# A vision tower's step order and its waits, replaced as a whole

### Which function is being tuned?

```python
h = _L0_tok_ref(x, L0_tok_W)
h = h + _L0_attn_ref(_layernorm(h), ...)
h = h + _L0_ffn_ref(_layernorm(h), ...)
h = h + _L1_attn_ref(_layernorm(h), ...)
h = h + _L1_ffn_ref(_layernorm(h), ...)

def _L1_attn_ref(input_states, ...):
    proj = jnp.einsum('bsd,ed->bse', input_states, in_proj_w)
    hidden, gate = jnp.split(proj.transpose(0, 2, 1), 2, axis=1)
    ...
    h = silu(h + conv_b[None, :, None])
    ssm_p = jnp.einsum('bis,ei->bse', h, x_proj_w)
    ts, Bm, Cm = jnp.split(ssm_p, [R, R + N], axis=-1)
    dt = jax.nn.softplus(jnp.einsum('bsr,ir->bsi', ts, dt_proj_w) + dt_proj_b)
    ...
    dA = jnp.exp(A[None, :, None, :] * dt[:, :, :, None])
    dBu = dt[:, :, :, None] * Bm[:, None, :, :] * h[:, :, :, None]

    def step(state, xs):
        dA_t, dBu_t, C_t = xs
        state = dA_t * state + dBu_t
        y = jnp.einsum('bin,bn->bi', state, C_t)
        return (state, y)
    ...
    y = (y + h * D[None, :, None]) * silu(gate)
    ...
    return jnp.einsum('bis,di->bsd', y, out_proj_w)
```

### Which lines change?

All lists of `AT` are replaced, so that steps stand in another order on the engines and banks are dealt out again. No step is added or taken away. Waits are added where the new order needs them; `last_of` picks the latest of several steps, whichever order they stand in. Each number is a step's place in the global order. Of the lists some shorter ones are shown. In a list of `front` the first entry is the load of patches. In a list of `mixer` the first entries are those of the three channel blocks (four each: projection, tap or raw copy, convolution, silu), then x-projection, copy and save, and then for each block the projection, its softplus, and in stages 1 and 3 a fix of the last step; in a list of `gate` projection and silu alternate.

```diff
@@ AT = dict( @@
...
-    front02=[82, 143, 149, 158, 162, 176, 188, 201, 203, 209, 214, 215, 222, 249, 250, 253, 271, 273, 275, 285, 309, 326, 343, 346, 379, 351, 381, 363, 383, 394, 401, 404, 414, 418, 419, 435, 441, 450, 456],
-    front13=[662, 831, 875, 912, 961, 967, 994, 1006, 1133, 1138, 1145, 1154, 1161, 1175, 1191, 1203, 1213, 1224, 1228, 1237, 1243, 1250, 1264, 1292, 1265, 1305, 1274, 1307, 1312, 1329, 1338, 1342, 1354, 1367, 1371, 1383, 1393],
...
-    mixer0=[233, 236, 242, 246, 228, 244, 245, 254, 232, 235, 247, 256, 257, 259, 290, 262, 267, 283, 287, 457, 486],
-    gate0=[237, 243, 305, 328, 461, 574],
-    mixer1=[515, 519, 540, 572, 523, 534, 573, 581, 542, 557, 616, 630, 643, 655, 656, 665, 672, 678, 711, 755, 798, 884, 893, 925],
-    gate1=[1031, 1040, 1047, 1074, 1053, 1078],
-    mixer2=[892, 908, 935, 985, 906, 947, 965, 987, 919, 955, 977, 992, 1008, 1014, 1033, 1099, 1108, 1219, 1261, 1364, 1395],
-    rows2=[1068, 1072, 1093, 1125, 1129, 1183, 1188, 1239],
-    gate2=[1347, 1362, 1381, 1434, 1485, 1497],
-    mixer3=[1397, 1408, 1418, 1441, 1411, 1423, 1458, 1479, 1445, 1461, 1473, 1493, 1506, 1517, 1521, 1518, 1535, 1550, 1519, 1552, 1576, 1553, 1557, 1633],
-    gate3=[1708, 1751, 1742, 1752, 1785, 1814],
...
+    front02=[132, 158, 160, 177, 179, 182, 183, 185, 206, 226, 243, 250, 251, 267, 268, 269, 275, 276, 282, 283, 302, 312, 313, 331, 338, 332, 339, 333, 340, 361, 366, 368, 369, 376, 378, 389, 391, 395, 428],
+    front13=[511, 823, 844, 847, 927, 973, 974, 1024, 1153, 1154, 1166, 1167, 1178, 1189, 1198, 1199, 1209, 1210, 1231, 1244, 1247, 1248, 1257, 1275, 1265, 1276, 1266, 1277, 1289, 1293, 1294, 1297, 1313, 1324, 1333, 1387, 1388],
...
+    mixer0=[231, 236, 241, 254, 229, 237, 242, 255, 230, 235, 245, 256, 258, 259, 260, 272, 273, 274, 279, 288, 289],
+    gate0=[233, 238, 234, 239, 411, 535],
+    mixer1=[452, 453, 517, 521, 471, 472, 518, 522, 481, 491, 552, 582, 595, 596, 597, 614, 619, 650, 620, 621, 651, 803, 804, 890],
+    gate1=[1021, 1054, 1046, 1055, 1047, 1056],
+    mixer2=[888, 889, 923, 987, 905, 907, 961, 989, 906, 918, 975, 990, 1012, 1017, 1114, 1078, 1107, 1148, 1149, 1150, 1151],
+    rows2=[1122, 1126, 1127, 1128, 1129, 1130, 1136, 1137],
+    gate2=[1338, 1355, 1351, 1363, 1360, 1366],
+    mixer3=[1398, 1406, 1408, 1419, 1399, 1407, 1444, 1466, 1436, 1443, 1458, 1467, 1485, 1486, 1499, 1498, 1539, 1545, 1525, 1540, 1546, 1541, 1542, 1603],
+    gate3=[1679, 1707, 1704, 1709, 1710, 1711],
...
@@ -353,6 +353,10 @@
                 key = (*key, PAIRS[key[1]][1] - 1)
             return sems[name], count[SHARED.get(name, name)][name, *key] * (16 if name in DMA_STEPS else 1)
+        def last_of(*steps):
+
+            return max((done(*step) for step in steps), key=lambda w: w[1])
+
         def x_ready(g, p):
             return x_loaded[p % 2], 16 * (1 + 2 * g + p // 2)
@@ -363,7 +367,7 @@
         def tables_read():
-            return [done("qw", 1, 2), done("m", J - 2), done("arow", J * NR - 1), done("brow", J * NR - 1), done("rate0")]
+            return [done("qw", 1, 2), done("qtot"), done("m", J - 2), done("arow", J * NR - 1), done("brow", J * NR - 1), done("rate0")]
         def emptied(*key):
@@ -653,6 +657,7 @@
                 elif name == "ratepick":
                     ready(name)
                     pe.wait_ge(rates_loaded, W_RATES)
+                    pe.wait_ge(ident_loaded, 16)
                     pe.transpose(ps(name)[:, 0:N], rpick, ident[0:N, 0:N]).then_inc(sems[name], 1)
                 elif name == "rategather":
                     ready(name)
@@ -683,6 +688,7 @@
                     pe.wait_ge(*done("turn1", g, p))
                     if g == 0 and p == 0:
                         pe.wait_ge(begun[2], W_FFN)
+                        pe.wait_ge(*done("amask", NH - 1))
                     for j in range(a, b):
                         for r in range(NR):
                             c0 = ((j - a) * NR + r) * TT
@@ -713,6 +719,8 @@
                     w = (b - a) * TT
                     ready(name, g, p, k)
                     pe.wait_ge(*done("turn2", g, p))
+                    if g == p == k == 0:
+                        pe.wait_ge(*done("consts"))
                     for m in range(2):
                         hc = 2 * k + m
                         for e in range(2):
@@ -946,8 +954,9 @@
                     if g and name == "turn1":
                         s = 2 * (g - 1) + p // 2
-                        act.wait_ge(*done("ginp", s, IC - 1))
-                        act.wait_ge(*done(projection(s + (p == 1)), s + (p == 1), IC - 1))
+                        act.wait_ge(*last_of(*(("ginp", s, c) for c in range(IC))))
+                        for r in range(s, s + 1 + (p == 1)):
+                            act.wait_ge(*last_of(*((projection(r), r, c) for c in range(IC))))
                     act.wait_ge(*done(f"tr{name[4]}", g, p))
                     act.activation(xT[0:DH, :, a * TT:b * TT], ps(f"tr{name[4]}", g, p)[0:DH, 0:2 * w].rearrange("p (e w) -> p e w", e=2), ACT.Copy).then_inc(sems[name], 1)
                 elif name in ("minus1", "minus2", "minus3"):
@@ -979,6 +988,8 @@
                     if (s, c) == (0, 0):
                         act.wait_ge(begun[3], W_MIXER)
                     act.wait_ge(*done("inp", s, c))
+                    if (s, c) == (0, 0):
+                        act.wait_ge(*done("rategather"))
                     if s >= 2:
                         act.wait_ge(*done("gated", s - 2, c))
                     src = ps("inp", s, c)
@@ -1014,7 +1025,9 @@
                     act.wait_ge(*done("tsm", s))
                     if s:
                         act.wait_ge(*done("save", s - 1))
-                        act.wait_ge(*done("dtp", s - 1, IC - 1))
+                        act.wait_ge(*last_of(*(("dtp", s - 1, c) for c in range(IC))))
+                    if s == 1:
+                        act.wait_ge(*last_of(*(("spread", n) for n in range(ROWS))))
                     act.activation(tsT[:, 0:width(s)], ps("tsm", s)[0:PROWS, 0:width(s)], ACT.Identity, bias=ident[0:PROWS, R:R + 1]).then_inc(sems[name], 1)
                 elif name == "brow0":
@@ -1083,6 +1096,7 @@
                     g, p = key
                     a, b = PAIRS[p]
                     act.wait_ge(*done("qt", g, p))
+                    act.wait_ge(*(done("fi", g - 1, b - 1) if g else done("sc", NG - 1, 2)))
                     pb = ps("qt", g, p)[0:DH].bitcast(BF16)[:, 0:4 * TT].rearrange("p (e w) -> p e w", e=2)
                     act.activation(qT[:, :, a * TT:b * TT], pb[:, :, 0:(b - a) * TT], ACT.Copy).then_inc(sems[name], 1)
                 elif name == "sgl":
@@ -1093,6 +1107,8 @@
                         act.wait_ge(*done("square", g, j - 2))
                     elif g:
                         act.wait_ge(*done("square", g - 1, J - 1 - j))
+                    else:
+                        act.wait_ge(*done("ao", NG - 1, 1 + j))
                     act.activation(sgl[:, j % 2, :], ps("fi", g, j, 1)[0:TT, :], ACT.Silu, scale=one(SC, j, small_b)).then_inc(sems[name], 1)
                 elif name == "square":
                     g, j = key
@@ -1118,6 +1134,10 @@
                     act.wait_ge(*done("q2t", g, p))
                     if p >= 2:
                         act.wait_ge(*done("out", g, p - 2))
+                    elif g:
+                        act.wait_ge(*done("out", g - 1, p + 2))
+                    if g == 0:
+                        act.wait_ge(*done("tok", NG - 1, 3))
                     act.activation(q2T[:, p % 2, 0:w], ps("q2t", g, p).bitcast(BF16)[:, 0:w], ACT.Copy).then_inc(sems[name], 1)
@@ -1185,6 +1205,7 @@
                                                  ALU.mult, ALU.add).then_inc(sems[name], 1)
                 elif name == "ratediag":
                     dve.wait_ge(rates_loaded, W_RATES)
+                    dve.wait_ge(*done("x0tok"))
                     dve.wait_ge(*done("ratepick"))
                     dve.tensor_tensor(rdiag, ps("ratepick")[:, 0:N].unsqueeze(1).to_broadcast([128, UNITS, N]), rlog.unsqueeze(2).to_broadcast([128, UNITS, N]),
                                       ALU.mult).then_inc(sems[name], 1)
@@ -1226,6 +1247,8 @@
                     g, p = key
                     a, b = PAIRS[p]
                     dve.wait_ge(*done(f"stats{name[4]}", g, p))
+                    if g and name == "aggr1":
+                        dve.wait_ge(*done(normed(3, g - 1, p), g - 1, p))
                     of = stats_b if name == "aggr4" else stats
                     if name == "aggr4" and (g, p) in SPREAD_G:
                         dve.wait_ge(*done("gps", g, p))
@@ -1338,6 +1361,8 @@
                     g, p = key
                     dve.wait_ge(*done("aggr4", g, p))
+                    if g:
+                        dve.wait_ge(*done("rinv4", g - 1, p))
```

(58 more changed lines are left out.)

34 lines of the change are left out of this document (6 added, 28 removed).

### What did one profiled run look like?

How to read it: one execution, slowest core, us unless ns; L and a number is a source line. 1 busy time by engine, 2 the same in 40 slices (tenths; PEclk the granted TensorE clock), 3 DMA queues, 4 the chain that set the end, 5 groups by cost and what they waited for, 6 DMA issues and landing times. The chain is left out here.

```text
span 464.3 us, 7834 instructions; the slowest of 8 cores (449.2 to 464.3 us)
## 1 busy us (share of the span) xinstructions
PE 399.0 (86%) x2379; PEld 328.4 (71%) x2379; DVE 366.5 (79%) x719; ACT 353.5 (76%) x795; POOL 315.8 (68%) x427
## 2 busy tenths in 40 slices
PE   6799999999799999979999889799975767466774
PEld 6789999776698787969757778677743645245544
DVE  0264461676799999868999999999984899999987
ACT  0245433459799899969989959999887699998875
POOL 0000021005678998969998989989995988999963
PEclk9999999999799999989999979999996697957978
DMA  7994040006960000993003991000028800000002
GB/s 205 268 211 126 1 114 6 1 0 171 247 205 0 1 0 9 191 225 89 1 2 78 260 247 58 0 1 1 1 65 190 226 1 0 1 1 1 15 17 74
DMA packets 18267, 38.44 MB, mean 83 GB/s; under 512 B 3649, under 2 KB 13537, under 8 KB 18130
## 3 DMA queue, kind: packets, MB, share of 16 engines
q1 hardware_dynamic: 16498, 37.73, 32.5%
q10 hardware_dynamic: 1728, 0.21, 0.4%
HBM read 36.53 MB, written 1.40 MB: 82 GB/s over the span
## 5 line engine op out<-in xcount | busy, mean ns | idle before, releaser
L1493 POOL TENSOR_TENSOR ssm_mem<-ssm_mem 128x448 f32<-128x448 f32 (+1 forms) x192 | 178.5, 948 | 25.2 <-DVE ssm_mem L1317 14.6
L1317 DVE TENSOR_TENSOR_SCAN ssm_mem<-bank,ssm_mem 128x452 f32<-128x452 f32 (+1 forms) x192 | 180.6, 969 | 4.9 <-ACT bank L1054 2.1
L811 PE MATMUL bank<-ident,ssm_mem 128*112 128x128 f32 (+1 forms) x672 | 104.2, 295 | 22.3 <-POOL ssm_mem L1493 22.1
L1054 ACT ACTIVATE bank<-ssm_mem,amat 128x448 f32<-128x448 f32 (+1 forms) x192 | 109.1, 579 | 14.0 <-DVE ssm_mem L1317 12.8
L811 PEld LDWEIGHTS bank<-ident,ssm_mem 128*112 128x112 f32 (+1 forms) x672 | 82.8, 145 | 41.9 <-POOL ssm_mem L1493 31.6
L1305 DVE TENSOR_TENSOR ssm_mem<-bank,ssm_mem 128x448 f32<-128x448 f32 (+1 forms) x144 | 77.2, 551 | 24.3 <-DMA ssm_mem<-rows_scratch 12.4
L1482 POOL TENSOR_TENSOR ssm_mem<-ssm_mem 128x448 f32<-128x448 f32 (+1 forms) x48 | 48.8, 1016 | 7.5 <-PE bank L811 5.5
L1054 ACT ACT_TABLE_LOAD x32 | 41.1, 1283 | 1.1 <-DVE bank L1294 0.6
L720 PE MATMUL bank<-xT,wfi 96*128 96x224 f32 (+1 forms) x192 | 37.9, 350 | 0.2 <-ACT xT L952 0.2
L1439 POOL TENSOR_TENSOR small<-small,nhalf 112x2 f32<-112x2 f32 x6 | 4.2, 694 | 48.6 <-DVE small L1238 48.6
L720 PEld LDWEIGHTS bank<-xT,wfi 96*128 96x128 f32 x192 | 34.6, 202 | 1.1 <-issue 0.4
(11 more groups left out here) (177 smaller groups left out, 781.6 us busy)
## 6 DMA issues: line engine op xcount, KB each, us to landing
ssm_mem<-rows_scratch SPq DMA_DIRECT2D x15, 896.0 KB, 13.7
ssm_mem<-rows_scratch SPq DMA_DIRECT2D x16, 672.0 KB, 16.2
front_mem<-in_xt SPq DMA_DIRECT2D x6, 672.0 KB, 12.1
out_tiles<-h SPq DMA_DIRECT2D x6, 168.0 KB, 2.1
ssm_mem<-in_q_in SPq DMA_DIRECT2D x1, 768.0 KB, 14.9
front_mem<-in_xt SPq DMA_DIRECT2D x2, 336.0 KB, 3.3
ssm_mem<-in_x0t SPq DMA_DIRECT2D x2, 294.0 KB, 4.9
wtok<-in_w_tok SPq DMA_DIRECT2D x2, 288.0 KB, 6.3
```

The lines of the kernel that those rows point to most:

```text
L811: mm = pe.matmul(bank[0:rows, YBANK, q * 128:(q + 1) * 128], st[:, i % STBUF, at:at + rows], ident[:], start=n == q == 0, stop=n == N - 1 ...
L1054: act.activation(carried(ps(name, i), s)[:, :, 1:], images(dt[:, c, :], s), ACT.Exp, scale=amat[:, c, n:n + 1]).then_inc(sems[name], 1)
L1317: dve.tensor_tensor_scan(st[:, i % STBUF, 0:n], bank[:, i % RATES, 0:n], st[:, i % STBUF, 0:n], 0.0, ALU.mult, ALU.add).then_inc(sems[name ...
L1493: pool.tensor_tensor(part, part, images(bc[:, 1, n, :], s), ALU.mult).then_inc(sems[name], 1)
```

### How long did it take before?

| what | before |
| --- | --- |
| time, median of 3 runs | 462.3 us (460.66 to 462.43) |
| profiled execution, span of the slowest core | 464.3 us |
| spans of the 8 cores | 449.2 to 464.3 us |
| PE busy (TensorE) | 399.0 us, 86% |
| DVE busy (VectorE) | 366.5 us, 79% |
| ACT busy (ScalarE) | 353.5 us, 76% |
| POOL busy (GpSimd) | 315.8 us, 68% |
| moved by DMA | 38.44 MB |

### Did it help?

Slower: a run takes 1.6% more time than it did.

The changed kernel takes 470.9 us (median of 4 runs, from 470.7) against 462.4 us; the ratio is 1.0165, 95% interval 1.0117 to 1.0213. Some executions of any kernel fall into a slower state; one such run of it (498.8 us) is left out of the ratio, and in the experiments such runs are left out of times and ratios alike. It is slower by 1.65%, where 2% faster was forecast.

What follows compares the result with a forecast made beforehand. VectorE, ScalarE and GpSimd were taken to share the limit through the scans, with VectorE's busy time a floor. From 462.3 us, 9 us of VectorE idle was subtracted, start, tail and added waits at nothing: 453 us, range 442 to 464.

Steps and rivals of the forecast that it cites:

- The start, bound by TensorE, and the tail hold the same work: Parts of the span before and behind the scans: claimed to keep the same work, with no change in time counted.
- the grouping: Softplus and silu steps set side by side on ScalarE: about ten fewer visits to another table, counted as a gain.
- The gain of the scans: Stretch of the scans: of an estimated 31 us of VectorE idle, 9 us were forecast to go.
- The reason given for it: ScalarE's table loads: some 20 fewer, 26 us of ScalarE, a third of it (9 us) counted as VectorE idle that goes.
- a microsecond or two: VectorE's waits for row transfers (12.4 us): may shrink this much, as the last patch load now precedes stage 1's save.
- The added waits are free: Waits added by the change: said to be on steps long done and priced at nothing.
- The strongest way to the other side: Side-by-side steps delay exponentials in bursts; scans starve a few microseconds at some ten groups, ending at 468 us; no separate chance.

### Why was the prediction wrong?

It forecast 453 us, 9 us less, and the kernel took 470.9 us. The main cause is a stall of 18.9 us at the start: TensorE stands for a load that four early steps need and that lands late.

- **"The start, bound by TensorE, and the tail hold the same work" failed, and it is the main cause.** The prediction put both parts at nothing. The start holds the same work, but not in the same order. The change moved four small steps that prepare the decay rates from places 133 to 218 to places 4 to 10, ahead of nearly all of TensorE's work. Their data is loaded last on ScalarE's queue and lands at 31.6 us. TensorE issues in order, so it stood 18.9 us at one transpose of 16 x 16, and the first scan came at 135.4 us instead of 111.4. With only those four steps put back the kernel took 451.5 us, 2.4% faster than before, and the first scan came at 116.2 us; with the order left alone and only the three loads issued first, 448.6 us; and the old order with those four steps moved early took 483.8 us against 461.7. The list of these steps was in the diff, but the prediction weighed the start by its sum of work and not by the first entries against the landing of their transfers.
- **Another 4.2 us of the later start are a price of the grouping itself.** The new lists set all three softplus steps of stage 0 ahead of the first exponential, and from the copy behind the x-projection to that exponential ScalarE takes 10.6 us instead of 6.4. The prediction counted the grouping only as a gain. This is read from the traces; no run moved these steps alone.
- **The tail was the same sentence's second error.** Behind the last scan the kernel takes 40.3 us instead of 34.9, and 40 to 43 us in every run with the new scan order. Putting these steps in their old relative order didn't shorten it (42.6 us); 23 more steps are left for it, and VectorE is busy 35.3 us there instead of 29.1.
- **The gain of the scans was of the right kind and too small.** VectorE's idle time between first and last scan was the thing to win, estimated at 31 us. It measured 30.5 us on the slowest core, but 15.8 to 28.3 us on the others, and 23.1 us on the slowest core when the old order was profiled again. With the stall removed 8.1 us are left, so 15 to 22 us went, not 9. The whole new order without its stall still takes only 2.4% less time, some 11 us, since the start is 3 to 5 us later and the tail 5 us longer.
- **The reason given for it was mostly another.** Table loads did fall, by 16 (the forecast said some 20), which frees 20.5 us of ScalarE. But the waits that went from VectorE are those for row transfers, 12.4 us where "a microsecond or two" was granted, and for TensorE's sums, 7.2 us. Before, the three cores that wait only 1.7 to 2.8 us for rows finish their scans in 303.0 to 305.5 us, the five that wait 9.9 to 12.4 us in 314 to 318 us. The wait for the exponential was 2.1 us before and 2.9 us with the stall removed. What the fewer loads do behind these waits is open: moving eight softplus and silu steps apart again brought 16 loads back and cost about 20 us, with 19.1 us of waits for the exponential, but it changed the places of these steps as well as the number of loads.
- **The added waits are free, as forecast:** with the old order and all of them the kernel took 461.7 us, ratio 0.9999.
- **The strongest way to the other side was not the one that happened.** It named scans starved by bursts of table changes, for 468 us. The time came near by luck: once the scans ran, VectorE waited only 3.0 us for the exponential. Such a burst delayed the first scan alone, by the 4.2 us above.

### What carries over to other kernels?

When an order is made anew, look first at what now stands at the front of each in-order engine and when its data lands; one early step on a late load stopped everything behind it here, and the scans, with VectorE over 90% busy, took nothing of the delay back. A wait for a transfer is judged by the chain that feeds it (projection, copy, save, load): here the waits that went lay behind such a chain that now stands earlier, though no run moved it alone. Steps set side by side save table loads and also hold back what stands behind them. And a changed order is best taken apart by spans between landmarks, since here +24.0, -24.5 and +5.4 us hid in +4.9.

### What did the runs show of the hardware?

A load of 8 KB on ScalarE's queue, issued at 15.85 us, took 14.4 us to land while SyncE's large loads filled the 16 DMA engines to 0.82 to 1.07 of their time; the one of 64 KB took 15.0 us. Issued as the first of all, that one landed in 6.8 us. In the page's queue table ScalarE's queue holds 0.21 MB in 1,728 packets, some 120 bytes each on average. The Trainium skill, "DMA: Bandwidth & Descriptors", section "Queues, rings and completion order", says that each DMA engine takes turns between its queues a packet at a time. No run here shows the turns themselves; if they hold, a queue of small packets advances one for each large packet of the other, which would fit the slow landing.

The stall has an echo in the clock. TensorE's granted clock fell to 0.50 (1.2 GHz) after it had stood, and was still 0.51 in the window from 34 to 38 us, in which it was busy throughout; at 38 us it was back at 1.00 (2.4 GHz). The same 12 products took 2.21 us in the kernel before, at 1.00, and 3.69 us here, 1.5 us more. The Trainium skill, "TensorE: Matmul & The Clock Gate", section "Wait — 56ns, not 53.3ns?", names the same two clocks, cold and warm, and the granted clock agrees with it.
